# Last expert-choice layer with plain fp32 down products and VectorE's work in a row, and a quarter of the split down products of the first such layer made plain

**Trace summary.** One profiled execution on the slowest core, in us unless ns is written; L12 is line 12 of the kernel. 1 busy time (PEld: TensorE's weight loads), 2 busy tenths in 40 slices (PEclk: granted clock), 3 DMA queues, 4 the chain that ended last, 5 costly groups with the idle time before them and its releaser, 6 DMA issues. The chain is left out here.

```text
span 1290.1 us, 19680 instructions; the slowest of 8 cores (1273.8 to 1290.1 us)
## 1 busy us (share of the span) xinstructions
PE 1141.3 (88%) x6942; PEld 880.6 (68%) x6942; DVE 846.4 (66%) x1817; ACT 681.0 (53%) x1378; POOL 353.0 (27%) x336
## 2 busy tenths in 40 slices
PE   6768999978878999799789999799799879999776
PEld 2444788845656878677567777677566658899775
DVE  2663668868987798658554443557666977555388
ACT  3414556558986665564553232464557778311164
POOL 0201235330003254127322121228214533100063
PEclk9766889988998999899799899899799979999868
DMA  1103800030008200250400000250404020000040
GB/s 41 46 18 109 219 1 1 1 90 2 2 2 251 76 1 1 55 176 1 132 10 3 3 4 2 54 177 1 133 1 132 1 74 1 1 2 2 9 125 5
DMA packets 34799, 63.27 MB, mean 49 GB/s; under 512 B 6590, under 2 KB 16802, under 8 KB 34380
## 3 DMA queue, kind: packets, MB, share of 16 engines
q1 hardware_dynamic: 34702, 62.02, 16.5%
HBM read 61.45 MB, written 0.56 MB: 48 GB/s over the span
## 5 line engine op out<-in xcount | busy, mean ns | idle before, releaser
L1651 PE MATMUL banks<-moe_a_xn_high,moe_a_w_up_high 128*128 128x512 f32 x256 | 124.1, 485 | 0.0
L1652 PE MATMUL banks<-moe_a_xn_low,moe_a_w_up_high 128*128 128x512 f32 x256 | 105.3, 411 | 0.0
L1653 PE MATMUL banks<-moe_a_xn_high,moe_a_w_up_low 128*128 128x512 f32 x256 | 105.2, 411 | 0.0
L1651 PE MATMUL banks<-moe_b_xn_high,moe_b_w_up_high 128*128 128x512 f32 x192 | 82.7, 430 | 1.1 <-DVE moe_b_xn_low L1334 1.1
L1652 PE MATMUL banks<-moe_b_xn_low,moe_b_w_up_high 128*128 128x512 f32 x192 | 76.6, 399 | 0.0
L1653 PE MATMUL banks<-moe_b_xn_high,moe_b_w_up_low 128*128 128x512 f32 x192 | 76.4, 398 | 0.0
L319 POOL TENSOR_SCALAR norm_xn<-x_residual,norm_rstd,norm_shift 128x128 f32<-128x128 f32 x8 | 4.0, 507 | 261.8 <-DVE norm_shift L294 261.8
L324 PE MATMUL banks<-ident,norm_xn 128*128 128x128 f32 x96 | 29.3, 436 | 46.1 <-ACT norm_xn L228 31.1
L1292 ACT ACTIVATE moe_a_silu<-banks 128x512 f32<-128x512 f32 x64 | 38.3, 598 | 55.1 <-PE banks L1653 55.1
L1343 DVE TENSOR_TENSOR moe_a_full<-moe_a_silu,banks 128x512 f32<-128x512 f32 x64 | 43.9, 685 | 34.3 <-ACT moe_a_silu L1292 33.2
L1651 PEld LDWEIGHTS banks<-moe_a_xn_high,moe_a_w_up_high 128*128 128x128 f32 x256 | 51.8, 202 | 20.1 <-issue 10.6
(11 more groups left out here) (560 smaller groups left out, 3365.8 us busy)
## 6 DMA issues: line engine op xcount, KB each, us to landing
moe_a_weight<-weights_by_expert SPq DMA_DIRECT2D x24, 512.0 KB, 9.2
moe_b_weight<-weights_by_expert SPq DMA_DIRECT2D x16, 512.0 KB, 10.7
moe_a_raw_up<-in_moe_up SPq DMA_DIRECT2D x2, 1024.0 KB, 10.3
moe_a_raw_down<-in_moe_down SPq DMA_DIRECT2D x2, 1024.0 KB, 13.1
window_slope<-in_win_slope SPq DMA_DIRECT2D x1, 2048.0 KB, 8.8
moe_b_raw_up<-in_moe_up SPq DMA_DIRECT2D x2, 1024.0 KB, 12.3
moe_b_raw_down<-in_moe_down SPq DMA_DIRECT2D x2, 1024.0 KB, 14.6
moe_a_raw_up<-in_moe_up SPq DMA_DIRECT2D x3, 512.0 KB, 5.1
```

The lines of the kernel that those rows point to most:

```text
L1651: pe.matmul(out, w_high, x_high, start=first, stop=False)
L1652: pe.matmul(out, w_high, x_low, start=False, stop=False)
L1653: return pe.matmul(out, w_low, x_high, start=False, stop=last)
```

**Starting point.**

| what | value |
|---|---|
| time before, median of 2 runs | 1316.4 us (1296.45 and 1336.36) |
| profiled execution, device time | 1291.9 us |
| its span on the slowest core | 1290.1 us |
| spans of all cores | 1273.8 to 1290.1 us |
| TensorE busy, share of the span | 1141.3 us, 88% |
| VectorE busy | 846.4 us, 66% |
| ScalarE busy | 681.0 us, 53% |
| GpSimd busy | 353.0 us, 27% |
| first expert-choice stage, plain down products | 928.8 to 980.7 us |
| first expert-choice stage, split down products | to 1029.8 us |
| last stage | from about 1221 us to the end |

**Reference program.**

```python
def _L3_ffn_ref(x, gate_w, w1, w2):          # called twice, x = x + 0.5 * _L3_ffn_ref(layernorm(x), ...)
    k = int(2.0 * t / e)
    scores = jnp.einsum('ntd,ed->nte', x, gate_w)
    probs = jax.nn.softmax(scores, axis=-1)
    g, m = jax.lax.top_k(probs.transpose(0, 2, 1), k)     # each expert picks its tokens
    xin = x[batch_idx, m]
    h = jnp.einsum('nekd,edf->nekf', xin, w1)
    h = jax.nn.gelu(h, approximate=False)
    h = jnp.einsum('nekf,efd->nekd', h, w2)
    out_tok = g[..., None] * h
    return jnp.zeros((n, t, d)).at[batch_idx, m].add(out_tok)
```

**Patch.** In `own_choice_stage` the down products take `raw_down` and the fp32 output of Gelu directly; the split down matrices, the rounded copy of `hidden` and VectorE's `low_of_hidden` are gone. VectorE runs the 8 rounds of the search, `keep_best`, the picks and all `weigh`s one after the other with nothing between them. TensorE makes the round sums at steps 0, 1, 3, 4, 6, 7, 9 and 10; it turns the products of all 8 experts and only then the weights, for which a PSUM bank is set free. A ring place of `w_up` is free once the up products have read it. In `choice_experts_stage` the fourth chunk of each group of four in the split half (8 chunks of 32) is multiplied plain, without its high and low parts, and the split down matrices are three chunks wide.

```diff
--- before.py
+++ after.py
@@ -898,7 +898,7 @@
         weight = [st.sb(f"weight{e}", [P, TOK]) for e in range(E)]
         hidden = st.sb("hidden", [P, HB, GROUP])
         parted = [st.sb(f"parted_{part}", [P, HB, GROUP], F32R) for part in PARTS]
-        w_down = [[st.sb(f"w_down{i}_{part}", [P, NC, D], F32R) for part in PARTS] for i in range(E - PARTED)]
+        w_down = [[st.sb(f"w_down{i}_{part}", [P, NC - 1, D], F32R) for part in PARTS] for i in range(E - PARTED)]
         stash = st.sb("stash", [P, STASHED, GROUP])
         scaled = st.sb("scaled", [P, 2, GROUP])
         wr = st.sb("wr", [P, E])
@@ -937,6 +937,12 @@
         def down_bank(step):
             return chip.psum[:, 4 + step % 2, :]
 
+        def is_parted(k):
+            return k >= FIRST_PARTED and k % NC < NC - 1
+
+        def parted_until(k):
+            return sum(is_parted(i) for i in range(k + 1))
+
         def down_rounded_at(j):
 
             e = PARTED + (j - 6) // 6
@@ -980,16 +986,16 @@
                         pe.wait_ge(stashed, step - 1)
                     else:
                         pe.wait_ge(scaled_done, step - 1)
-                if k < FIRST_PARTED:
+                if not is_parted(k):
                     pe.wait_ge(hidden_done, k + 1)
                     pe.matmul(down_bank(step), raw_down[:, e, c, :], hidden[:, k % HB, :], start=(c == 0),
                               stop=(c == NC - 1)).then_inc(down_done, 1)
                 else:
                     if k % PER == 0:
                         pe.wait_ge(down_split, e - PARTED + 1)
-                    pe.wait_ge(parted_done, k - FIRST_PARTED + 1)
+                    pe.wait_ge(parted_done, parted_until(k))
                     split_product(pe, down_bank(step), [w[:, c, :] for w in w_down[e - PARTED]],
-                                  [h[:, k % HB, :] for h in parted], first=(c == 0), last=(c == NC - 1)).then_inc(down_done, 1)
+                                  [h[:, k % HB, :] for h in parted], first=(c == 0), last=False).then_inc(down_done, 1)
 
             route_logits(pe)
             for k in range(CHUNKS + AHEAD):
@@ -1018,7 +1024,7 @@
 
             def round_down(e):
                 wait_matrices(act, chip, e, all_in)
-                act.copy(w_down[e - PARTED][0][:, :, :], raw_down[:, e, :, :]).then_inc(down_high, 1)
+                act.copy(w_down[e - PARTED][0][:, :, :], raw_down[:, e, 0:NC - 1, :]).then_inc(down_high, 1)
 
             round_matrix(0)
             for g in range(GROUPS):
@@ -1031,7 +1037,7 @@
                     if j >= HB:
                         act.wait_ge(down_done, j - HB + 1)
                     act.activation(hidden[:, j % HB, :], up_bank(j), ACT.Gelu).then_inc(hidden_done, 1)
-                if FIRST_PARTED <= j < CHUNKS:
+                if is_parted(j) and j < CHUNKS:
                     high_of_hidden(j)
                 e = rounded_at(j)
                 if e is not None:
@@ -1080,8 +1086,8 @@
             for part in range(3):
                 keep_best(dve, part)
             for j in range(FIRST_PARTED, CHUNKS + AHEAD):
-                if j < CHUNKS:
-                    dve.wait_ge(high_done, j - FIRST_PARTED + 1)
+                if is_parted(j) and j < CHUNKS:
+                    dve.wait_ge(high_done, parted_until(j))
                     dve.tensor_tensor(parted[1][:, j % HB, :], hidden[:, j % HB, :], parted[0][:, j % HB, :].bitcast(F32),
                                       ALU.subtract).then_inc(parted_done, 1)
                 if j in SCALE_AT:
@@ -1096,7 +1102,7 @@
 
             def low_down(e):
                 pool.wait_ge(down_high, e - PARTED + 1)
-                pool.tensor_tensor(w_down[e - PARTED][1][:, :, :], raw_down[:, e, :, :],
+                pool.tensor_tensor(w_down[e - PARTED][1][:, :, :], raw_down[:, e, 0:NC - 1, :],
                                    w_down[e - PARTED][0][:, :, :].bitcast(F32), ALU.subtract).then_inc(down_split, 1)
 
             def add(step):
@@ -1399,13 +1405,11 @@
         raw_up = st.sb("raw_up", [P, E, hidden_dim])
         raw_down = st.sb("raw_down", [P, E, NC, D])
         w_up = [[st.sb(f"w_up{p}_{part}", [P, hidden_dim], F32R) for part in PARTS] for p in range(RING)]
-        w_down = [[st.sb(f"w_down{p}_{part}", [P, NC, D], F32R) for part in PARTS] for p in range(RING)]
         xn_own = st.sb("xn_own", [P, OWN])
         xn_parts = [st.sb(f"xn_own_{part}", [P, OWN], F32R) for part in PARTS]
         x_picked = st.sb("x_picked", [P, SHARES, OWN_TILES * D])
         x_own = st.sb("x_own", [P, OWN_TILES, D])
-        full = st.sb("full", [P, 2, HC * OWN])
-        hidden = [st.sb(f"hidden_{part}", [P, HB, HC * OWN], F32R) for part in PARTS]
+        hidden = st.sb("hidden", [P, HB, HC * OWN])
         stash = st.sb("stash", [P, E, OWN])
         weights_picked = st.sb("weights_picked", [E, OWN])
         wr = st.sb("wr", [P, E])
@@ -1427,24 +1431,22 @@
         x_steps, xn_steps = st.sem("x_steps"), st.sem("xn_steps")
         x_high, x_split, x_own_done = st.sem("x_high"), st.sem("x_split"), st.sem("x_own_done")
         w_high, w_split = st.sem("w_high"), st.sem("w_split")
-        up_done, full_done, high_done = st.sem("up_done"), st.sem("full_done"), st.sem("high_done")
+        up_done = st.sem("up_done")
         hidden_done, down_done, stashed = st.sem("hidden_done"), st.sem("down_done"), st.sem("stashed")
         pick_steps, weights_turned, weights_ready = st.sem("pick_steps"), st.sem("weights_turned"), st.sem("weights_ready")
         turned, weighed = st.sem("turned"), st.sem("weighed")
         block = st.block()
         psum = chip.psum
         up, down = psum[:, 0:2, :], psum[:, 4:6, 0:OWN]
-        turned_banks = (2, 6, 3, 7)
-
-        SEARCHED = ROUNDS
-        TURN_AT = SEARCHED + 4
+        turned_banks = (2, 6, 7)
+        SUM_AT = [0, 1, 3, 4, 6, 7, 9, 10]
 
         def turned_product(e):
 
-            place = e % (E - 1)
-            return psum[:, turned_banks[place // 2], place % 2 * OWN:(place % 2 + 1) * OWN].rearrange("p (t d) -> p t d", d=D)
-
-        weights_by_token = psum[:, turned_banks[-1], OWN:OWN + OWN_TILES * E].rearrange("p (t e) -> p t e", e=E)
+            bank, half = (turned_banks[e // 2], e % 2) if e < E - 2 else (e - (E - 2), 0)
+            return psum[:, bank, half * OWN:(half + 1) * OWN].rearrange("p (t d) -> p t d", d=D)
+
+        weights_by_token = psum[:, 3, 0:OWN_TILES * E].rearrange("p (t e) -> p t e", e=E)
 
         @block.sync
         def _(sp):
@@ -1472,8 +1474,7 @@
             def low_of_weights(e):
                 p = e % RING
                 pool.wait_ge(w_high, e + 1)
-                pool.tensor_tensor(w_up[p][1][:, :], raw_up[:, e, :], w_up[p][0][:, :].bitcast(F32), ALU.subtract)
-                pool.tensor_tensor(w_down[p][1][:, :, :], raw_down[:, e, :, :], w_down[p][0][:, :, :].bitcast(F32),
+                pool.tensor_tensor(w_up[p][1][:, :], raw_up[:, e, :], w_up[p][0][:, :].bitcast(F32),
                                    ALU.subtract).then_inc(w_split, 1)
 
             for e in range(RING):
@@ -1489,7 +1490,7 @@
                 if j == 0:
                     pe.wait_ge(w_split, e + 1)
                 if k >= 2:
-                    pe.wait_ge(full_done, k - 1)
+                    pe.wait_ge(hidden_done, k - 1)
                 for i in range(HC):
                     c = j * HC + i
                     mm = split_product(pe, up[:, k % 2, i * OWN:(i + 1) * OWN],
@@ -1498,13 +1499,15 @@
 
             def down_product(k):
                 e, j = k // HALVES, k % HALVES
+                if k == 0:
+                    wait_matrices(pe, chip, 0, all_in)
                 if j == 0 and e >= 2:
                     pe.wait_ge(stashed, e - 1)
                 pe.wait_ge(hidden_done, k + 1)
                 for i in range(HC):
                     c = j * HC + i
-                    mm = split_product(pe, down[:, e % 2, :], [w[:, c, :] for w in w_down[e % RING]],
-                                       [h[:, k % HB, i * OWN:(i + 1) * OWN] for h in hidden], first=(c == 0), last=(c == NC - 1))
+                    mm = pe.matmul(down[:, e % 2, :], raw_down[:, e, c, :], hidden[:, k % HB, i * OWN:(i + 1) * OWN],
+                                   start=(c == 0), stop=(c == NC - 1))
                 mm.then_inc(down_done, 1)
 
             def turn_product(e):
@@ -1519,24 +1522,18 @@
             route_turn(pe)
             ups(1)
             for k in range(STEPS):
-                if k < SEARCHED:
-                    sum_round(pe, k)
+                if k in SUM_AT:
+                    sum_round(pe, SUM_AT.index(k))
                 if k + 2 < STEPS:
                     ups(k + 2)
                 down_product(k)
-                if k == TURN_AT:
-                    pe.wait_ge(pick_steps, SHARES)
-                    for t in range(OWN_TILES):
-                        mm = nc_t(pe, weights_by_token[:, t, :], weights_picked[:, t * P:(t + 1) * P], chip)
```

(53 more changed lines are left out.)

**Outcome.** The edit saved 1.1% of the run time.

The changed kernel takes 1280.9 us (median of 12 runs) where the kernel before takes 1297.2 us (median of 10, the two of the table above among them); the ratio is 0.9885, 95% interval 0.9862 to 0.9908, so 1.15% or 15 us less (12 to 18 us by the interval). The profiled execution has spans of 1262.2 to 1278.6 us on the cores (1273.8 to 1290.1 before).

What follows compares the result with a forecast made beforehand. The prediction took VectorE to set the pace of the last stage; 11 us gained there and 2 us in the first expert-choice stage make 13 of about 1295, so 1283 us, range 1270 to 1304.

Steps and rivals of the forecast that it cites:

- The search, 3.5 us: Last stage, search: eight rounds took about 26 us and need about 22.5 at 2.80 a bare round; 3.5 us gained.
- once the clock is back VectorE alone sets the end: Last stage: TensorE and VectorE level in the first search rounds at 0.52 clock; afterwards only VectorE sets the end.
- Two low parts between the steps that keep the best, 2 us: Last stage, keeping of the best: VectorE's low parts between its steps go, 2 us gained.
- The tail without low parts between the weighings, 4 us: Last stage, weighings at the end: no VectorE low parts between them any more, 4 us gained.
- TensorE's earlier start, 1.5 us: Last stage: TensorE starts without waiting for the low part of the down matrix, 1.5 us gained.
- TensorE's price, 0.2 us for each plain product of 512 columns: TensorE: a plain down product of 512 columns is dearer than a split one, about 0.85 us, 0.2 more a chunk.
- The case in which half clock lasts through the stage (1300 us): Last stage: TensorE's 16 steps of 3.0 us end after VectorE's search, the weighing waits for turned products; 1300 us.
- The first expert-choice stage, 2 us: Split half: a quarter of chunks lose 0.7 us of VectorE each, TensorE gains 0.2 a chunk; 2 us gained.

**Why the prediction was right, and which of its terms were not.**

The prediction was 1283 us from about 1295, a gain of 13 us or 1%, most of it in the last stage; measured were 1280.9 us, a ratio of 0.9885. The total held, and so did the cause in outline: VectorE set the end of the last stage and its row became shorter. The terms of the sum were partly wrong and made up for each other, so that the total came out this near is in part luck.

- *The search, 3.5 us.* It gave 1.1 us (26.7 to 25.6), and this is the step that failed: "once the clock is back VectorE alone sets the end". At full clock a round takes 2.6 us when nothing waits, so 8 rounds would be about 21 us; on core 0 they took 25.4. Two things stretch them. A round's sum on TensorE can stand behind two steps of up and down products of about 1.6 us each; VectorE's waits for the sums were 6.8 us on core 0, 3.0 of them more than the sums themselves need. And the 128x1 update of the bound, 0.16 us long, took up to 1.1 us where GpSimd was at work, 1.9 us more in all. With 16 unused low parts put back into VectorE's row the waits were 1.4 us, and the search only 0.8 us longer. With a sum in each step of TensorE the waits fell by 2 us, the hold-ups beside GpSimd grew by 1 us, and the search fell to 24.8 us.
- *Two low parts between the steps that keep the best, 2 us.* The piece lost 5.0 us (12.1 to 7.1) and is the term most undersized. With the low parts back it was 8.3 us, so they are worth 1.2. The other 3.8 us are GpSimd's low parts of the matrices, which had stood beside this piece; there are now half as many, and they end before it. In the trace before, three operations of VectorE and a low part beside GpSimd were together 3.8 us longer than the same ones without it. With 5 unused subtractions of GpSimd put beside it in the changed kernel, the piece rose from 7.1 to 9.7 us on every core, the scan in it from 2.28 to 3.08. The Trainium skill, "SBUF — State Buffer", section "Who interferes with whom", says that a VectorE instruction with two SBUF inputs contends with a GpSimd instruction that reads SBUF, while one with a single SBUF input outside the two-port modes does not. The trace agrees: beside these 5 subtractions the two-input operations grew by 0.8 to 1.0 us, and the count with its accumulator, which has one input, stayed at 1.26 us.
- *The tail without low parts between the weighings, 4 us.* It gave 4.3 us (12.0 to 7.7); 3.0 of them came back with the low parts.
- *TensorE's earlier start, 1.5 us.* It gave nothing; the piece to the first count is 0.9 us longer (9.3 to 10.2). The end of this piece is VectorE's own row of softmax and trial rows, in which the copy of the probabilities (128x1024) took 1.64 us where it had taken 0.69 on the same core; TensorE's earlier up products were not on that path. That GpSimd's next matrix stood beside this copy is seen in the trace and was not tried by itself.
- *TensorE's price, 0.2 us for each plain product of 512 columns.* This was right. In both kernels a chunk of the plain half of the first expert-choice stage came every 1.55 us on TensorE at full clock where nothing held it up, and a chunk with split down products every 1.36, so 0.19 us more; in the last stage a plain product of 256 columns took 0.43 us and a split one, of three matmuls, 0.36. The Trainium skill, "FP8 and Floating Point Precision", section "TensorE Precision Notes", has true fp32 as four passes through the array. The trace is near it but not equal: 0.43 to 0.36 is 1.2, where four passes against three would be 1.33. The case in which half clock lasts through the stage (1300 us) did not come; the search of core 0 ran at a mean granted clock of 0.90, and 0.81 before.
- *The first expert-choice stage, 2 us.* It gave 3.1 us (48.7 to 45.6 on every core, and a ratio of 0.9959 with this part alone). The mechanism was right: with 8 unused low parts put back on VectorE alone the piece was 48.7 us. The size was off twice. The prediction's own figures, 0.7 us less on VectorE and 0.2 more on TensorE for each of 8 chunks, come to 4 us, and it does not say why it put 2. And the 8 low parts had taken 11.8 us on core 0, not 5.6, since a two-input operation of 128x512 on VectorE took up to 1.8 us where GpSimd was beside it and 0.69 where not. VectorE's busy time in this half fell by 6 us (41.98 to 36.05); why only half of that reached the length was not taken apart.

The main cause of the measured outcome is thus VectorE's row in both stages. Of the 9.9 us of the last stage 5.1 are its own low parts; most of the rest, 3.8 us in the keeping of the best, is VectorE no longer held up by GpSimd. With both put back (and each expert's matrix place freed only after its down products, as before), the stage was 62.3 us in the median against 63.1 before; there the hold-up fell in the search, where VectorE was busy 27.9 us with instructions that took 23.7 without GpSimd's extra work. TensorE's clock is not the cause: in the kernel before, two cores had a mean granted clock of 0.93 in the search and four had 0.81, and their last stages were equally long (63.1 and 63.3 us against 62.6 to 63.3). How the last 1 us or so is shared among the new order of the turns, the clock and the plain products was not taken apart.

**What to carry to other kernels.**

Take work off an engine's row and price it by piece: where the row comes to wait for another engine instead (6.8 us of waits in this search once the low parts were gone) most of the saving is swallowed, and where it waits for nobody it counts in full. Price the work that leaves GpSimd as well, by the two-input VectorE operations that stand beside it. And a stage that is sped up at one place can meet another engine's work at a worse moment: the faster search with a sum in each step made the stage 2.9 us longer.

**What was not expected of the hardware.**

An operation of VectorE with two SBUF inputs that meets a subtraction of GpSimd was longer by up to 1.1 us, nearly the whole of GpSimd's 1.28 us, however small it was. In the chain of waits of the changed kernel the update of the bound, a 128x1 operation, is once 1.20 us and once 0.17; the third line is GpSimd on the same core:

```profile
1237.95 1.20 DVE moe_b_low L485
...
1251.30 0.17 DVE moe_b_low L485
```

```profile
1237.85 1.27 POOL L1468 TENSOR_TENSOR moe_b_x_picked<-moe_b_x_picked 128x512 f32<-128x512 f32 x1
```

In the changed kernel's search the 8 cores have 30 updates of the bound or the trial that took over 0.25 us in place of 0.16, and each of the 30 began while GpSimd was at work. In 28 of them GpSimd's operation was a subtraction or an addition of 128x512, and the update ended within 0.02 us of it: it lasted as long as GpSimd still had to go, about 0.3 us where it met the end and 1.1 to 1.2 where it met the start.

GpSimd's 128x512 subtraction is itself 1.28 us alone, and 5 of them beside VectorE took 10.65 us, so both engines lost: 4.3 us on GpSimd and 3.6 us in four operations of VectorE. With a sum in each step of TensorE, a single GpSimd subtraction that began 0.06 us before the scan took its usual 1.28 us and the scan 3.37 in place of 2.28: the one that came first was not slowed, and the other was longer by nearly all of it.
